# Eight slots of the token stage: the last level of T scaled on ScalarE, cross products added by TensorE

**Profiler page.** The page is one execution under the profiler, slowest core; times in us unless marked ns, Lnnn a source line. Parts: engine busy times, 40 slices in busy tenths (PEclk is TensorE's granted clock), DMA queues, the critical chain, the costliest instruction groups (busy, mean ns, idle before and its releaser), DMA issues.

```text
span 309.5 us, 8500 instructions; the slowest of 8 cores (308.8 to 309.5 us)
## 1 busy us (share of the span) xinstructions
PE 267.3 (86%) x2497; PEld 240.0 (78%) x2497; DVE 218.1 (70%) x569; ACT 168.4 (54%) x357; POOL 178.5 (58%) x143
## 2 busy tenths in 40 slices
PE   0048789879999999999999999996789999999980
PEld 0048678768888888898888898984689899999970
DVE  2998589698889898988898989898484322333224
ACT  1330448867676767675767575742534554445312
POOL 0589826436565656565656556563141988888710
PEclk9999999999999999999999999999999999999997
DMA  6891025988749456476495535455100855300001
GB/s 125 267 334 50 4 102 117 212 296 161 216 125 237 153 201 172 174 184 193 114 204 182 184 118 191 121 191 160 43 3 16 295 202 204 104 0 3 0 1 68
DMA packets 10252, 44.32 MB, mean 143 GB/s; under 512 B 1760, under 2 KB 2656, under 8 KB 10208
## 3 DMA queue, kind: packets, MB, share of 16 engines
q1 hardware_dynamic: 10208, 43.79, 48.2%
HBM read 43.19 MB, written 0.59 MB: 141 GB/s over the span
## 4 chain that ended last, share of the span: by engine, by line
PE 70%; DVE 15%; issue 8%; ACT 4%; POOL 1%; DMA 1%; DVEq 1%; ACTq 0%; POOLq 0%
PE bank L204 40%; PE bank L1042 21%; PE bank L1093 3%; DVE bank L257 2%; PE bank L1048 2%; DVE cv L694 2%; DMA tok_par<-in_tokpar 1%; PE bank L990 1%; DVE tok_T L262 1%; POOL wlo L863 1%; DVE tok_T L256 1%; ACT whi L330 1%; DVE v_un L667 1%; DVE bank L751 1%; PE bank L935 1%
## 5 line engine op out<-in xcount | busy, mean ns | idle before, releaser
L863 POOL TENSOR_TENSOR wlo<-stage,whi 128x1024 fp32r<-128x1024 f32 x49 | 122.7, 2506 | 14.6 <-ACT whi L330 14.6
L204 PE MATMUL bank<-hhi,whi 128*128 128x268 f32 (+1 forms) x260 | 77.7, 299 | 1.1 <-POOL wlo L863 0.6
L204 PE MATMUL bank<-hhi,wlo 128*128 128x268 f32 (+1 forms) x260 | 74.2, 285 | 0.0
L204 PE MATMUL bank<-hlo,whi 128*128 128x268 f32 (+1 forms) x260 | 74.0, 285 | 0.0
L1042 PE MATMUL bank<-wohi,ys 128*128 128x512 f32 x192 | 70.7, 411 | 1.4 <-ACT ys L459 1.1
L908 POOL TENSOR_TENSOR M<-Z,G 128x256 f32<-128x256 f32 x32 | 23.5, 735 | 68.0 <-DVE Z L702 64.9
L330 ACT ACTIVATE whi<-stage 128x1024 fp32r<-128x1024 f32 x49 | 51.8, 1058 | 8.4 <-DMA stage<-in_w_mix 4.5
L694 DVE SCALAR_TENSOR_TENSOR cv<-bank,par,cv 128x256 f32<-128x256 f32 x96 | 46.4, 483 | 13.1 <-ACT cv L435 4.4
L204 PEld LDWEIGHTS bank<-hhi,whi 128*128 128x128 f32 x260 | 48.8, 188 | 7.4 <-issue 6.7
L204 PEld LDWEIGHTS bank<-hlo,whi 128*128 128x128 f32 x260 | 49.0, 189 | 0.1
L204 PEld LDWEIGHTS bank<-hhi,wlo 128*128 128x128 f32 x260 | 48.8, 188 | 0.0
(11 more groups left out here) (179 smaller groups left out, 482.1 us busy)
## 6 DMA issues: line engine op xcount, KB each, us to landing
stage<-in_w_mix SPq DMA_DIRECT2D x32, 768.0 KB, 6.0
stage<-in_w_ffn SPq DMA_DIRECT2D x16, 768.0 KB, 4.9
DEC<-decay SPq DMA_DIRECT2D x16, 256.0 KB, 7.5
stage<-in_w_bc SPq DMA_DIRECT2D x1, 512.0 KB, 6.7
out<-acc SPq DMA_DIRECT2D x2, 256.0 KB, 2.1
tok_x<-in_x SPq DMA_DIRECT2D x1, 136.0 KB, 3.6
par<-in_par SPq DMA_DIRECT2D x1, 128.0 KB, 6.8
w_dt<-in_w_dt SPq DMA_DIRECT2D x1, 128.0 KB, 5.6
```

The lines of the kernel that those rows point to most:

```text
L204: mm = nc.tensor.matmul(outs, wx[i % WSLOTS][:, wcol], hx(k), start=(k == 0 and nth == 0), stop=(k == KE - 1 and nth == 2))
L863: tt(wlo[i % WSLOTS][:], stage[i % STAGES][:, 0:2 * E], whi[i % WSLOTS][:].bitcast(F32), ALU.subtract).then_inc(wt["lo"], 1)
```

**Starting point.**

| what | before |
|---|---|
| median of 3 runs | 311.64 us (311.25 to 311.82) |
| profiled execution, its own time | 311.02 us |
| its span on the slowest core | 309.5 us (cores 308.8 to 309.5) |
| PE, DVE, ACT, POOL busy in the span | 86%, 70%, 54%, 58% |
| granted TensorE clock from 24 to 44 us | 1.00 |
| ScalarE copy of part 0's sums to tok_Y | starts 32.27 us, takes 0.81 us |
| first product with X2 on TensorE | 36.61 us |
| GpSimd's last level of T ends | 30.69 us |

**Reference program.**

```python
dA = (1.0 + dtA / 2) / (1.0 - dtA / 2)
Ct = B[None] * C / (1.0 - dtA / 2) * dt[:, None]
V = jnp.exp(dA_log[:, :, None] * l)          # dA ** l, l = 0..511
K = 2.0 * jnp.einsum('chn,hnl->chl', Ct, V).real
...
h = _layernorm(h + attn(h)); h = _layernorm(h + ffn(h))
```

**Change tried.** SHARE = 8: for slots 0 to 7 VectorE no longer does the last level of T. ScalarE multiplies the first half of T by the real factor (both planes) into the second half, and by the negated imaginary and the imaginary factor into cross, a view of the temporary. The two are not joined: TensorE adds V times cross to the same sums, with the planes swapped. VectorE's pieces are now slots 8 to 11, 12 to 15 and 16 to 21, its lower levels of slots 12 to 21 are interleaved otherwise, and the order of slots and of TensorE's waits changes.

```diff
--- before.py
+++ after.py
@@ -51,10 +51,12 @@
 PARTS = ((0, 48), (48, 64), (64, TT))
 OWN = 22
 SPLIT = 12
-PIECES = ((0, 8), (8, SPLIT), (SPLIT, 16), (16, OWN))
+SHARE = 8
+PIECES = ((SHARE, SPLIT), (SPLIT, 16), (16, OWN))
 POOL_PIECES = ((OWN, 26), (26, TI))
 POOL_WAIT = 16
-SLOTS = tuple(range(SPLIT)) + tuple(range(OWN, TI)) + tuple(range(SPLIT, OWN))
+SLOTS = (tuple(range(SHARE, SPLIT)) + tuple(range(4)) + tuple(range(OWN, 26)) + tuple(range(4, SHARE))
+         + tuple(range(26, TI)) + tuple(range(SPLIT, OWN)))
 
 
 WCOLS = 3 * E
@@ -124,6 +126,7 @@
             V = tb("tok_V", [P, 2, TI, LB])
             T = tb("tok_T", [P, 2, TI, AC])
             tmp_t = tb("tok_tmp_t", [P, 2, TI * AC // 2])
+            neg = tb("tok_neg", [P, SHARE])
             Y = tb("tok_Y", [P, (MAIN_GROUPS + 1) * P])
         DEC = sb("DEC", [P, NJ, 2 * CP * CHUNK])
         cv = sb("cv", [P, 2, NB, CHUNK])
@@ -180,7 +183,7 @@
         pgate = ph
         pup = [bank[:, 5, 0:TOK], bank[:, 2, 0:TOK]]
 
-        t = sems("tok_", "x par exp dv pw v0 t0 pool T TP mm Y tr X2 hi lo")
+        t = sems("tok_", "x par exp dv pw v0 t0 pool base T TP TA mm Y tr X2 hi lo")
         c = sems("const_", "ident par bpar msk A bias w_dt eye ones eps eT0")
         s_stage = [sem(f"stage{i}") for i in range(STAGES)]
         s_dec = [sem(f"dec{i}") for i in range(len(DEC_PARTS))]
@@ -260,6 +263,8 @@
             re, im = z[:, 0, lo:hi, n:2 * n], z[:, 1, lo:hi, n:2 * n]
             put(tt(re, re, of[:, 1], ALU.subtract if sign > 0 else ALU.add))
             last(tt(im, im, of[:, 0], ALU.add if sign > 0 else ALU.subtract))
+
+        cross = tmp_t[:].rearrange("p k (i n) -> p k i n", n=AC // 2)[:, :, 0:SHARE]
 
         def part_of(tmp, n, lo, hi):
 
@@ -359,6 +364,12 @@
             nc.scalar.activation(one[:, 0, 1:, :], one[:, 0, 0:1, :].to_broadcast([P, 2 * CP - 1, CHUNK]), ACT.Copy).then_inc(g["eye"], 1)
             act.wait_ge(g["eye"], 1)
             nc.scalar.activation(one[:, 1], one[:, 0], ACT.Copy).then_inc(g["eye"], 1)
+            act.wait_ge(t["base"], 1)
+            for i in range(SHARE):
+                re, im = pw[:, POW - 1, 0, i:i + 1], pw[:, POW - 1, 1, i:i + 1]
+                nc.scalar.activation(T[:, :, i, AC // 2:], T[:, :, i, 0:AC // 2], ACT.Copy, scale=re).then_inc(t["TA"], 1)
+                nc.scalar.activation(cross[:, 0, i], T[:, 0, i, 0:AC // 2], ACT.Copy, scale=neg[:, i:i + 1]).then_inc(t["TA"], 1)
+                nc.scalar.activation(cross[:, 1, i], T[:, 1, i, 0:AC // 2], ACT.Copy, scale=im).then_inc(t["TA"], 1)
             for part, (lo, hi) in enumerate(PARTS):
 
                 act.wait_ge(t["mm"], part + 1)
@@ -598,28 +609,29 @@
 
             piece_done = lambda ins: ins.then_inc(t["T"], 1)
             dve.wait_ge(t["dv"], turned_out)
-            for lev, (lo, hi) in enumerate(PIECES[0:2]):
-                dve.wait_ge(t["dv"], level)
-                apart_own(T, POW - 1, AC // 2, lo, hi)
-                product = chain[0]
+            dve.wait_ge(t["dv"], level)
+            ts(neg[:], own_pow[POW - 2][:, 1, 0:SHARE], -1.0, None, ALU.mult).then_inc(t["base"], 1)
+            lo, hi = PIECES[0]
+            apart_own(T, POW - 1, AC // 2, lo, hi)
+            product = chain[0]
+            apart_own(T, VPOW, NB, SPLIT, OWN)
+            level = chain[0]
+            dve.wait_ge(t["dv"], product)
+            join_own(piece_done, T, AC // 2, lo, hi, -1)
+            dve.wait_ge(t["dv"], level)
+            join_own(put, T, NB, SPLIT, OWN, -1)
+            for lev in (1, 2):
+                dve.wait_ge(t["dv"], chain[0])
                 apart_own(T, VPOW + lev, NB * 2 ** lev, SPLIT, OWN)
-                level = chain[0]
-                dve.wait_ge(t["dv"], product)
-                join_own(piece_done, T, AC // 2, lo, hi, -1)
-                dve.wait_ge(t["dv"], level)
+                dve.wait_ge(t["dv"], chain[0])
                 join_own(put, T, NB * 2 ** lev, SPLIT, OWN, -1)
-                level = chain[0]
-            dve.wait_ge(t["dv"], level)
-            apart_own(T, POW - 2, AC // 4, SPLIT, OWN)
             dve.wait_ge(t["dv"], chain[0])
-            join_own(put, T, AC // 4, SPLIT, OWN, -1)
-            dve.wait_ge(t["dv"], chain[0])
-            for lo, hi in PIECES[2:]:
+            for lo, hi in PIECES[1:]:
                 apart_own(T, POW - 1, AC // 2, lo, hi)
             dve.wait_ge(t["dv"], chain[0] - 2)
+            join_own(piece_done, T, AC // 2, *PIECES[1], -1)
+            dve.wait_ge(t["dv"], chain[0] - 1)
             join_own(piece_done, T, AC // 2, *PIECES[2], -1)
-            dve.wait_ge(t["dv"], chain[0] - 1)
-            join_own(piece_done, T, AC // 2, *PIECES[3], -1)
 
             def turn(part):
                 dve.wait_ge(t["tr"], part + 1)
@@ -946,6 +958,8 @@
                         needed = [i for i, (low, high) in enumerate(pieces) if any(low <= slot < high for slot in slots)]
                         if needed:
                             pe.wait_ge(ready, needed[-1] + 1)
+                    if max(slots) < SHARE:
+                        pe.wait_ge(t["TA"], 3 * (max(slots) + 1))
                     if part == 1 and first == lo // 2:
 
                         pe.wait_ge(t["T"], len(PIECES))
@@ -958,6 +972,16 @@
                                 mm = nc.tensor.matmul(dst, V[rows, r, slot, :],
                                                       T[rows, r, slot, :].rearrange("p (h l n) -> p l h n", l=A_LO, n=NB),
                                                       start=(r == 0), stop=(r == 1), skip_group_check=True)
+                    if max(slots) < SHARE:
+
+                        for r in range(2):
+                            for q, slot in enumerate(slots):
+                                for s_ in range(2):
+                                    rows = slice(64 * s_, 64 * s_ + 64)
+                                    dst = ps[part][32 * q:32 * q + 32, s_, at:at + AC].rearrange("p (l h n) -> p l h n", l=A_LO, n=NB)
+                                    mm = nc.tensor.matmul(dst[:, :, A_HI // 2:], V[rows, 1 - r, slot, :],
+                                                          cross[rows, r, slot].rearrange("p (h l n) -> p l h n", l=A_LO, n=NB),
+                                                          start=False, stop=(r == 1), skip_group_check=True)
                 mm.then_inc(t["mm"], 1)
 
             def turn_sums(part):
```

**Outcome.** New time over old: 1.0081, so slower.

The changed kernel takes 314.13 us (314.03 to 314.14 in the runs compared), the kernel before 311.64 us beside it: the ratio is 1.0081, with a 95% interval of 1.0058 to 1.0104. That is 2.5 us slower. Executions in which one die ran slowed (325.6 us of before, 336.8 us of after) are left out. Repeated later, the change took 313.93 us beside 311.16 us, a ratio of 1.0090 (1.0064 to 1.0117), or 2.8 us.

The account below looks back on a forecast made before the run. ScalarE's slots, awaited by TensorE's in-order sums, were to bound it: ready at 30.6 us, plus 0.7, 1.9 hold-clock, 1.0 last groups, 1.1 copy, transposes near 35.3 instead of 34.16; about 1.1 us lost: 312.6 us, range 310.6 to 314.0.

Parts of the forecast that it names:

- VectorE is freed of about 1.9 us: VectorE's last level of T: product and join pairs for eight slots removed, about 1.9 us; done near 31.5 us.
- VectorE did not work without a gap before: Forecast's reading of the kernel before: VectorE works on T without a gap, last level from 24.05 to 33.24 us.
- the sums of eight slots, not of sixteen: Forecast's reading of TensorE before the change: the last sixteen slots' sums of part 0 end at 32.11 us.
- ScalarE needs 6.2 us for its 24 instructions, 0.75 to 0.8 us a slot: ScalarE's added work from about 24.3 us: eight slots take 6.2 us, ready at 30.6 us.
- The line through the plain copies: ScalarE's copy times: 0.24 us at 64 elements, 1.06 at 1024, or 0.85 ns an element; scale column 0.09 us more.
- Break-even is at 5.0 us of ScalarE's time: ScalarE's time for slots 0 to 7 at which the change would neither gain nor lose: 5.0 us.
- 0.7 us for four slots' sums with doubled products: TensorE after ScalarE's slots are ready at 30.6 us: 0.7 us for four slots with doubled products.
- 1.9 us for the hold-clock products: TensorE's hold-clock products, behind the sums of ScalarE's slots: 1.9 us, against 2.05 us in the kernel before.
- All behind is a chain from X2, lost in full: Everything behind the transposes is a chain from X2, so their delay of about 1.1 us is lost in full.
- The transposes start near 35.3 us: TensorE's transposes that open the rest of the kernel start near 35.3 us instead of 34.16.

Follow-up runs that it names:

- the one with the early copies: Changed kernel, but ScalarE's 24 instructions for slots 0 to 7 copy constants, without scale column, long before VectorE's levels are done: 311.90 us, ratio 1.0024.

**Why the prediction was wrong.**

It said slower by about 1.1 us (312.6 us, 310.6 to 314.0); measured were 2.5 us, 314.13 us. The direction was right, and the time lies just above the range; a repeat took 313.93 us, 2.8 us over the kernel before beside it. The main cause of the measured loss is that TensorE's granted clock falls to half, on six of eight cores, during or behind the second of its two waits for ScalarE, where it idles for 0.65 to 1.05 and then for 1.5 us: with the second wait filled by five products that nobody reads, and nothing else changed, the clock stayed at 1.00 on all cores and the kernel took 312.22 us instead of 313.93, beside 311.16 to 311.17 us for the kernel before. The other 1.05 us come from the number of the cross products, the short matmuls that now add the imaginary terms of slots 0 to 7: with the wait filled and these products left out it took 311.01 us.

- **VectorE is freed of about 1.9 us.** Right: its last row of T ends at 30.80 us instead of 32.59 on the same core. It buys nothing: TensorE's sums of the late ScalarE slots and the hold-clock products are in front. Two readings beside it were wrong without weight in the sum: VectorE did not work without a gap before (it idled for 0.47 us at 29.5 us), and TensorE's row of 64 recorded matmuls behind the hold-clock products is the sums of eight slots, not of sixteen.
- **ScalarE needs 6.2 us for its 24 instructions, 0.75 to 0.8 us a slot.** Too much: 5.4 us, 0.67 a slot. The line through the plain copies, and the 0.09 us for a scale column, were right: read at 64 and 32 elements they give 0.33 and 0.30 us, and the rows show 0.33 and 0.31. I had taken the operands for twice their size (a half of T is 32 elements a plane, not 64). The Trainium skill, ScalarE: Activation LUTs, "What ACT_TABLE_LOAD costs", states 186 ns and 0.833 ns an element, 93 ns more for each pointer operand, and an overlap of 93 ns: worked out from these figures, one slot takes an estimated 0.67 us, and the trace agrees.
- **Break-even is at 5.0 us of ScalarE's time.** This was worked out with little more than 0.3 us for the cross products of four slots, and a full clock. With 5.4 us of it and the products left out, cores that kept their clock ended as before the change (308.9 to 309.1 us). ScalarE's lateness alone costs next to nothing.
- **0.7 us for four slots' sums with doubled products.** Too little: 0.8 to 2.1 us, by core, and 1.50 on the slowest. With the wait filled and the clock full, TensorE also stops for 0.45 to 1.1 us in all, at two places, waiting for no engine. Cross products with 4 columns instead of 32 cost no less (312.73 against 312.22 us), so it is their instructions, not their work in the array.
- **1.9 us for the hold-clock products, eight matmuls that nobody reads.** This is the step that failed most. I took a duration measured at a granted clock of 1.00 for a constant, and put an idle stretch of 1.5 us, with a microsecond of short matmuls behind it, ahead of it. On six cores the products took 3.2 to 3.8 us, since the granted clock had fallen to 0.50. The idle time followed from my own sum, by which slots 4 to 7 are ready at 30.6 us only, but I did not ask what it does to the clock. Since the slowest core sets the time, one core with a fallen clock is enough: the two cores that kept it ended 0.9 and 1.8 us later than before the change, those that lost it 2.2 to 3.6 us later.
- **All behind is a chain from X2, lost in full.** Right: the spans moved by as much as the transposes did, 3.3 and 3.2 us on one core, 0.9 and 0.9 on another.
- **The transposes start near 35.3 us.** On the core for which this was worked out, which kept its clock, they start at 35.03. That is near by luck in part: ScalarE's slots came 0.6 us earlier than in the sum, and the way from there took 5.04 us instead of 4.7.

The Trainium skill, TensorE: Matmul & The Clock Gate, "What's actually happening", says that the gate follows how busy the array has been lately and that throttled is its default. That agrees: the kernel before had idle stretches of up to 1.34 us here, with the 2.05 us of hold-clock products between the last two, and kept 1.00; the changed one had 0.65 to 1.05 and then 1.5 us with a microsecond of short matmuls between them, and kept it on two cores of eight only. In the profiles of the changed kernel, of its repeat and of the one without cross products, 24 cores in all, the clock stayed on all six whose first wait was 0.60 us or less and fell on 12 of the 14 where it was 0.81 us or more; no run varied this wait alone.

**What to carry to other kernels.**

Products that only hold the clock belong in the longest wait, and a change that moves a wait has to move or add them: here five more of them gave back 1.7 of 2.8 us. Moving the eight there instead gave back less (312.74 us), as a stop of 2 us appeared where they had stood. When the work is handed to TensorE as many short matmuls, count its instructions and not only its columns: here 4 columns cost what 32 did. Behind a stretch of short matmuls an "issue" stop is a price like any other, and on every core where it shows it is at the same instruction. And a microsecond freed on one engine is worth only what the next engine in line can take: look first at the in-order queue that joins them.

**What the runs showed of the hardware that I had not expected.**

TensorE can outrun the supply of its own instructions. In the kernel before and in every one with the cross products the stops that are put down to issue stand at fixed places: counted from the first sum, after 182 recorded matmuls in the kernel before (a record may be missing; 0.2 to 0.5 us, on three cores) and after 183 in the changed one, in the one with the filled wait, in the one with the early copies and in the one with four-column products, although what stands before differs; the next is 125 or 126 recorded matmuls on. Where the rows show TensorE stopping at both, the two starts after them are 3.7 to 4.0 us apart (30.36 and 34.07 us, 30.02 and 33.71, 30.38 and 34.37), in one case 4.75. That is a recorded matmul with its weight load every 29 to 32 ns, an estimate from these starts, while the sums run at 13 ns each (64 in 0.85 us). With the hold-clock products moved away from between them the second stop grew to 1.7 to 2.4 us.

125 matmuls and as many weight loads are about 250 instructions. The page of the changed kernel's profile has 22 packets on one of its two instruction queues with 0.36 MB in all, 16 KB each. Their times in the traces fit the stops: in the kernel with the filled wait, core 0, two of these packets run from 27.74 to 28.92 and from 31.68 to 32.82 us, and TensorE starts again at 30.36 and 34.07, 1.4 and 1.3 us after their ends. In all the profiles there are 74 places where, at the matmuls counted above, 0.3 us or more lie between two starts of TensorE; at each of them the later start is 1.2 to 1.6 us behind the end of such a packet. In the two kernels without cross products TensorE comes to its 183rd recorded matmul 2.5 to 4.7 us after the packet's end and does not stop. So the stops are waits for these blocks, as far as times can show it; no run changed the supply itself. The Trainium skill, Runtime: NRT & Kernel Launch, "Instruction fetch mechanics", states blocks of 16 KiB, 256 instructions, fetched while the current one is executed, and calls the cost of a boundary mostly hidden. The size and the spacing agree; hidden it is not here, where a stop measured 0.16 to 2.4 us.
